# A routed feed-forward kernel: loads that wait for all sends, roots behind the places, and low halves moved to GpSimd

## The chip, the cores and the metric

The kernel runs on one core of a Trainium2 chip. Its time is the device time of one launch in microseconds. Instructions run on TensorE (matrix products), VectorE, ScalarE, GpSimd and SyncE; SyncE only issues DMAs here. ScalarE and GpSimd issue a few DMAs of their own. The engines run side by side and wait for each other through semaphores only.

## The reference, cut to what matters

Four layers follow one another on `x` of 4 × 1024 tokens of 256 numbers; each adds its result to `x`:

```python
x = x + _L0_xattn_ref(_layernorm(x), ctx, W, b)            # attention to 77 context rows
x = x + _L0_ffn_ref(_layernorm(x), w_router, w1, b1, w2, b2)   # 8 experts, the best 2 of each token
x = x + _L1_xattn_ref(ctx, ctx, _layernorm(x), Wk, Wv, bv, Wq, bq, Wo, bo)
x = x + _L1_ffn_ref(_layernorm(x), w_gate, w_up, w_down)   # quantised to integers and to -1, 0, 1
...
logits = xf @ w_router
probs = softmax(logits)
topk_w, topk_idx = top_k(probs, 2)
h = gelu(einsum('te,ieh->tih', xf, w1) + b1)
out = einsum('tih,ihe->tie', h, w2) + b2
out = sum(out * weights, axis=1)                            # weights: topk_w at topk_idx, else 0
```

The change lies in the second layer: in how the tokens are brought to their experts.

## The kernel before, in words

**Routing stage.** The 4096 tokens go through in eight parts of 512 (`PARTS`), as a software pipeline of twelve periods (`PERIODS`). Each engine has one loop over the periods, and `AT1` says in which period after its loading a part reaches each step. A part is loaded into `xa`, its statistics are taken (`stats1`), and the reciprocal square roots follow (`rstds`, a chain of thirteen small VectorE instructions for one or two layer norms at once, ended by the semaphore `roots`). ScalarE normalises (`norm1`), TensorE transposes (`turn1`), makes scores, and after ScalarE's exponentials (`exps1`) and the transposed probabilities (`probsT_out`) the attention product (`attend1`); VectorE adds it to `xa` (`x1`). Then come the second layer norm (`stats2`, the same `rstds`, `norm2`), the router (`logits`, `gate_max`, `gate_exps`, `picked_experts`), the count of tokens ahead (`ranks` on TensorE) and `places`, which writes into `x_slot` the row in the DRAM tensor `sent` to which each token goes, once for each of its two experts.

A row of `sent` holds the normalised token as two 16-bit floats, a high one and a low one, then its expert weights and its number. ScalarE makes the high part of `rows` (`rows_cast`), VectorE the low part (`low_rows`). GpSimd writes the token numbers (`numbered`) and sends the part with eight indirect DMAs (`send`, each of 128 rows); `rows_sent` counts what has landed. `rows` has two buffers, so `rows_cast` waits for the sends of two parts earlier.

Beside this the experts' weights are split in two 16-bit halves. 32 pieces of 128 × 1024 numbers are loaded through a ring of four buffers (`stage`), four in a period. For each, ScalarE makes the high half (`high_half`), and VectorE or GpSimd the low one (`low_half`): VectorE for the first two of a period, GpSimd for the last two. A low half frees its buffer (`low_done`) for the load of four pieces later.

**Blocks.** After the last part VectorE makes the tables (`block_row`, `block_expert`, semaphore `tables`): the rows of each expert are cut into blocks of 256, 39 in all. The last block of an expert may be only partly filled; a DMA of zero rows (`pads`, from `zrow`) fills the rest of it, one for each expert, at `pad_row`. For each block SyncE loads the rows by a transposing DMA (`load_block`) and the tails (`load_meta`); TensorE multiplies with the first weights (`widen_block`), ScalarE applies gelu, VectorE splits the result, TensorE multiplies with the second weights (`narrow_block`), and GpSimd adds the result to the tokens with an indirect DMA. The blocks are sorted by the time at which they fill. The third and fourth layer run in the same loop, in units of 256 tokens, beside the blocks, and after them in a tail whose order is written out by hand.

**Names that the change touches.** On SyncE, `load_block(0)` stands behind this:

```python
PADS, WHOLE = (0, 1, 2, 3), 3 * PARTS // 4
...
for s in range(2):
    sp.wait_ge(rows_sent[s], SENT // PARTS * WHOLE)
sp.wait_ge(tables, 1)
```

So the first loads wait for the sends of six of the eight parts; the waits for all the sends and pads stand in the block loop (once ahead of block 16's load, once at block 6 ahead of the transposing loads of the fourth layer's weights). The pads are issued by SyncE in the first four turns of the block loop. On VectorE the order within a period is `stats2`, `stats1`, `max1`, `rstds`, `places`, `low_rows`, two `low_half`, `gate_max`, `picked_experts`, `x1`. On GpSimd it is `numbered`, `send`, then two `low_half`. On ScalarE it is `xT2_out`, `rows_cast`, two `high_half`, `exps1`, `norm1`, `gate_exps`, `probsT_out`, a `high_half`, `norm2`, `xT1_out`, the last `high_half`.

Of the kernel before, what the change touches and what calls it, by code (L numbers as in the profile page):

```python
# [32 lines left out]
E, TOP, H = 8, 2, 1024  # L33
# [4 lines left out]
PARTS = TILES // TJ  # L38
# [18 lines left out]
PERIODS = PARTS + 4  # L57
TILE0 = FIRST + 5
SUMS, MEANS, QUANTS, TURNS = (0, 1, 2), 3, (3, 4, 5), 6
PADS, WHOLE = (0, 1, 2, 3), 3 * PARTS // 4  # L60
STEPS = TILE0 + TILES + 2
TAIL = NBLK - TILE0 - 1
LATE, LATE_DOWN = 14, 23
# [30 lines left out]
def build(nc, x, ctx_in, w0, b0, wr, w1, b1, w2, b2, wk, wv, bv, wq, bq, wo, bo, wg, wu, wd, out):  # L94
# [7 lines left out]
    with ExitStack() as keep:  # L102
# [3 lines left out]
        def sem(name):  # L106
            return keep.enter_context(nc.semaphore(name))

        def pair(name):

            return [sem(f"{name}{s}") for s in range(ST)]
# [157 lines left out]
        rows_sent = pair("rows_sent")  # L269
# [6 lines left out]
        zeros_made, count_mm, tables, pads_sent = sem("zeros_made"), sem("count_mm"), sem("tables"), sem("pads_sent")  # L276
# [21 lines left out]
        SENT = 16 * TJ * TOP * PARTS // 2  # L298

        def part_at(n, stage_name):

            u = n - AT1[stage_name]
            return u if 0 <= u < PARTS else None
# [21 lines left out]
        def unit_at(n, stage_name):  # L326

            k, rest = divmod(n - FIRST - AT[stage_name], PER)
            return k if not rest and 0 <= k < UNITS else None

        def tile_at(n):

            return n if 0 <= n < TILES else None
# [40 lines left out]
        def block_rows(rows_ap, row):  # L374
            return rows_ap[bass.ds(row, BLK), :].rearrange("(h p) c -> p h c", p=P)
# [28 lines left out]
        def pads(eng, experts):  # L404

            eng.wait_ge(zeros_made, 1)
            eng.wait_ge(pads_placed, 1)
            for e in experts:
                row = eng.value_load(pad_row[0:1, e:e + 1], min_val=0, max_val=E * REGION - BLK)
                eng.dma_start(block_rows(sent, row), zrow[:]).then_inc(pads_sent, 16)  # L410
# [3 lines left out]
        def _(sp):  # L414
# [45 lines left out]
                        load_piece(4 * part_at(n, "weights") + q)  # L460

            sp.wait_ge(b2_saved, 32)
            for s in range(2):
                sp.wait_ge(rows_sent[s], SENT // PARTS * WHOLE)
            sp.wait_ge(tables, 1)

            def load_block(n):

                row = sp.value_load(block_row[0:1, n:n + 1], min_val=0, max_val=VOID)
                sp.dma_start_transpose(out=bxT[n % ST][:].bitcast(U16), in_=sent[bass.ds(row, BLK), 0:2 * D])\  # L470
                  .then_inc(bx_in[n % ST], 16)

# [59 lines left out]
            for n in range(NBLK):  # L532
                if unit_at(n, "load") is not None:
                    load_x2(unit_at(n, "load"))
                if tile_at(n - TILE0 - 1) is not None:
                    turned_inner(n - TILE0 - 1)
                if unit_at(n, "store") is not None:
                    output(unit_at(n, "store"))
                if 0 < n < NBLK - 1:
                    load_meta(n + 1)  # L540
                if n + 1 in SUMS:
                    tern_in_piece(2 * SUMS.index(n + 1))
                    tern_in_piece(2 * SUMS.index(n + 1) + 1)
                if n + 1 in QUANTS:
                    tern_in_piece(6 + 2 * QUANTS.index(n + 1))
                    tern_in_piece(6 + 2 * QUANTS.index(n + 1) + 1)
                if n in QUANTS:
                    tern_out_piece(2 * QUANTS.index(n))
                    tern_out_piece(2 * QUANTS.index(n) + 1)
                if n + 4 == 4 * WHOLE - 8:  # L550
                    for s in range(2):
                        sp.wait_ge(rows_sent[s], SENT)
                    sp.wait_ge(pads_sent, 16 * E + 16)
                if n + 4 < NBLK:
                    sp.wait_ge(hid_mm, PAIRS * (n + 3))
                    load_block(n + 4)
                if unit_at(n, "turn_xq") is not None:
                    turned_integers(unit_at(n, "turn_xq"))
                if n in PADS:
                    pads(sp, range(2 * PADS.index(n), 2 * PADS.index(n) + 2))  # L560
                if n == TURNS:
                    for s in range(2):
                        sp.wait_ge(tern_saved[s], 16 * 3)
                        sp.wait_ge(rows_sent[s], SENT)
                    sp.wait_ge(pads_sent, 16 * E + 16)
                    for w, turned in enumerate((wgT, wuT, wdT)):
                        sp.dma_start_transpose(out=turned[:], in_=tern_rows[w]).then_inc(tern_back, 16)
            load_x2(15)
# [21 lines left out]
        def _(pool):  # L590
# [56 lines left out]
            for n in range(PERIODS):  # L647
                more, u = part_at(n, "halves"), part_at(n, "send")
                if u is not None:
                    numbered(u)  # L650
                    send(u)
                if more is not None:
                    for q in range(2, 4):
                        low_half(4 * more + q)

            o = Order(pool, pool_order3)
# [41 lines left out]
        def _(act):  # L698
# [142 lines left out]
                    high_half(4 * more + 3)  # L841

            act.wait_ge(tables, 1)

            def gelu_pair(n, p, e):
# [206 lines left out]
        def _(dve):  # L1053
# [6 lines left out]
            def step(instruction):  # L1060
                o.did(instruction)
                o.sync()
# [18 lines left out]
            def rstds(n):  # L1081

                one, two = part_at(n, "stats1"), part_at(n, "stats2")
                if one is None and two is None:
                    return
                if one:
                    dve.wait_ge(ln1, one)
                if two:
                    dve.wait_ge(ln2, two)
                of = slice(0 if one is not None else 1, 2 if two is not None else 1)  # L1090
                ve, y, t, off = (nt[:, i, of, :] for i in (0, 1, 3, 4))
                shape = [P, of.stop - of.start, TJ]
                step(v.scalar_tensor_tensor(ve, mv[:, of, :, 1], LN_EPS, ones[:, 0:1].unsqueeze(2).to_broadcast(shape),  # L1093
                                            ALU.add, ALU.mult))
                step(v.scalar_tensor_tensor(t.bitcast(I32), ve.bitcast(I32), 1, nothing[:, 0:1].unsqueeze(2).to_broadcast(shape),
                                            ALU.logical_shift_right, ALU.bitwise_or))
                step(v.scalar_tensor_tensor(y.bitcast(I32), t.bitcast(I32), -1.0, guess[:, 0:1].unsqueeze(2).to_broadcast(shape),
                                            ALU.mult, ALU.add))
                for _ in range(3):
                    step(v.scalar_tensor_tensor(t, y, -0.5, y, ALU.mult, ALU.mult))  # L1100
                    step(v.tensor_tensor(t, t, ve, ALU.mult))
                    step(v.scalar_tensor_tensor(y, t, 1.5, y, ALU.add, ALU.mult))
                v.scalar_tensor_tensor(off, mv[:, of, :, 0], -1.0, y, ALU.mult, ALU.mult).then_inc(roots, 1)
# [22 lines left out]
            def low_half(q):  # L1126

                which = stage_piece(q)[1]
                hi, lo = ((w1h, w1l), (w2h, w2l))[which]
                dve.wait_ge(high_done[q % STAGES], q // STAGES + 1)  # L1130
                v.tensor_tensor(lo[:, weight_at(q), :], staged(q), hi[:, weight_at(q), :], ALU.subtract)\  # L1131
                 .then_inc(low_done[q % STAGES], 1)
# [74 lines left out]
            for n in range(PERIODS):  # L1207
                if part_at(n, "stats2") is not None:
                    stats2(part_at(n, "stats2"))
                if n and part_at(n, "stats1") is not None:  # L1210
                    stats1(part_at(n, "stats1"))
                if part_at(n, "max1") is not None:
                    max1(part_at(n, "max1"))
                if n:
                    rstds(n)
                if part_at(n, "places") is not None:
                    places(part_at(n, "places"))
                if part_at(n, "low_rows") is not None:
                    low_rows(part_at(n, "low_rows"))
                if part_at(n, "halves") is not None:  # L1220
                    low_half(4 * part_at(n, "halves"))
                    low_half(4 * part_at(n, "halves") + 1)
                if part_at(n, "gate_max") is not None:
                    gate_max(part_at(n, "gate_max"))
                if part_at(n, "picks") is not None:
                    picked_experts(part_at(n, "picks"))
                if part_at(n, "x1") is not None:
                    x1(part_at(n, "x1"))
                o.clear()
# [674 lines left out]
```

## Time and profile before

| | us |
|---|---|
| median of 3 runs | 808.24 |
| lowest and highest | 807.85 and 809.13 |
| the profiled execution | 808.26 |
| its span, first to last instruction | 806.5 |
| busy: TensorE, VectorE, ScalarE, GpSimd | 701.5, 560.2, 512.8, 347.4 |
| first product of the first block starts at | 201.35 |

The profile is of one execution; its instants count from the start of the span. Busy time is the sum of the times of an engine's instructions; a share of the span says little where stages differ, so the stages are read one by one. In lists of instructions "[0.82 <-ACT ...]" behind a line means that the engine stood idle 0.82 us just before it, and what ended that.

### The profile page before, as it was taken

The page shows a single profiled execution, that of the slowest core. Times are in us where ns is not written, and L with a number is a line of the kernel's source. Part 1 is how long each engine was busy: PE and PEld are TensorE (multiplying, and loading weights), DVE is VectorE, ACT ScalarE, POOL GpSimd, SP SyncE.
Part 4 walks back from the last instruction along what each step waited for, and adds up shares of the span by engine and source line. Part 5 has one row for each costly group of instructions (what it writes and reads, how often), then busy time and mean ns, then how long its engine had stood idle before and what let it go on. Part 6 is the DMA issues. An engine that isn't in the chain of part 4 may idle for free.

```text
span 806.5 us, 18251 instructions
## 1 busy us (share of the span) xinstructions
PE 701.5 (87%) x5240; PEld 562.0 (70%) x5240; DVE 560.2 (69%) x1661; ACT 512.8 (64%) x992; POOL 347.4 (43%) x638
## 2 busy tenths in 40 slices
PE   5686767661999999999999999999999999997665
PEld 4555656551888888888887887887888888884322
DVE  3659888863566544365778778778778778777884
ACT  4677566530435633555877877877877877875865
POOL 1332667777133322454544544534534535535310
PEclk9796555555999999999999999999999999999777
DMA  7646577233669773433344434444444435434233
GB/s 253 192 143 219 186 221 229 100 122 115 163 159 205 174 130 64 68 42 61 62 80 73 81 73 74 80 74 76 84 69 76 91 62 81 73 48 74 59 65 79
DMA packets 154574, 88.31 MB, mean 109 GB/s; under 512 B 104924, under 2 KB 149615, under 8 KB 154481
## 3 DMA queue, kind: packets, MB, share of 16 engines
q1 hardware_dynamic: 139889, 67.95, 34.3%
q0 software_dynamic: 14304, 18.92, 13.8%
q8 instruction: 50, 0.82, 0.4%
q14 instruction: 43, 0.35, 0.2%
q10 hardware_dynamic: 288, 0.27, 0.1%
HBM read 33.50 MB, written 31.32 MB: 80 GB/s over the span
## 4 chain that ended last, share of the span: by engine, by line
PE 67%; DVE 13%; POOL 5%; issue 5%; ACT 5%; DMA 4%; SPq 1%; ACTq 0%; DVEq 0%; POOLq 0%
PE ps L1493 65%; POOL sent L643 3%; PE ps L1496 2%; DMA sent<-rows,x_slot 2%; DVE stat L1067 2%; POOL x_rows L671 1%; DMA xa<-in_x 1%; DVE hm L1355 1%; ACT xn L725 1%; DVE xa L1116 1%; ACT w1h L716 1%; ACT pr L756 1%; DMA stage<-in_L_ffn_w 1%; DVE w1l L1131 1%; DVE nt L1093 1%
## 5 line engine op out<-in xcount | busy, mean ns | idle before, releaser
L671 POOL DMA_INDIRECT x_rows<-by,meta x78 | 125.8, 1613 | 281.0 <-ACT by L864 248.7
L1493 PE MATMUL ps<-bxT,w1h 128*128 128x256 f16 x1248 | 208.5, 274 | 7.9 <-issue 7.9
L1493 PE MATMUL ps<-bxT,w1l 128*128 128x256 f16 x624 | 171.0, 274 | 0.0
L1493 PE MATMUL ps<-w2h,hidh 128*128 x624 | 170.5, 273 | 0.0
L1493 PE MATMUL ps<-w2l,hidh 128*128 x624 | 170.1, 273 | 0.0
L1493 PE MATMUL ps<-w2h,hidl 128*128 x624 | 170.1, 273 | 0.0
L853 ACT ACTIVATE hid<-ps,bcols 128x256 f32<-128x256 f32 x312 | 127.4, 469 | 50.0 <-PE ps L1493 48.0
L1269 DVE CAST hidh<-hid 128x512 f16<-128x512 f32 x156 | 69.4, 445 | 104.5 <-ACT hid L853 55.6
L1493 PEld LDWEIGHTS ps<-bxT,w1h 128*128 x1248 | 121.2, 98 | 29.4 <-issue 8.0
L1271 DVE TENSOR_TENSOR hidl<-hid,hidh 128x512 f16<-128x512 f32 x156 | 108.0, 692 | 5.4
L643 POOL DMA_INDIRECT sent<-rows,x_slot x64 | 70.4, 1100 | 40.2 <-DVE x_slot L1177 21.4
L1493 PEld LDWEIGHTS ps<-w2h,hidh 128*128 128x128 f16 x624 | 61.7, 99 | 12.4
L1493 PEld LDWEIGHTS ps<-bxT,w1l 128*128 x624 | 61.5, 98 | 7.4
L1493 PEld LDWEIGHTS ps<-w2l,hidh 128*128 128x128 f16 x624 | 61.1, 98 | 7.7
L1493 PEld LDWEIGHTS ps<-w2h,hidl 128*128 128x128 f16 x624 | 61.1, 98 | 7.1
L864 ACT ACTIVATE by<-ps,meta 128x256 f32<-128x256 f32 x78 | 32.3, 463 | 44.4 <-PE ps L1493 44.4
L626 POOL TENSOR_TENSOR w2l<-stage,w2h 128x1024 f16<-128x1024 f32 x16 | 33.9, 2133 | 54.3 <-ACT w2h L716 54.3
L901 ACT ACTIVATE xn<-xe_all,nt 128x255 f32<-128x255 f32 (+1 forms) x64 | 34.9, 592 | 34.0 <-POOL nt L683 33.1
L1493 PE MATMUL ps<-wuT,xqT 128*128 128x512 bf16 x128 | 40.9, 406 | 13.1 <-DVE w1h L1347 6.5
L1496 PE MATMUL ps<-ident,xn 128*128 128x128 f32 x192 | 37.7, 353 | 14.1 <-ACT xn L725 5.1
L678 POOL TENSOR_TENSOR nt<-nt 128x2 f32<-128x2 f32 x96 | 40.3, 420 | 22.3 <-DVE nt L1285 17.3
L1496 PEld LDWEIGHTS ps<-ident,xn 128*128 128x128 f32 x192 | 31.0, 186 | 21.6 <-ACT xn L725 7.9
(201 smaller groups left out, 1283.2 us busy)
## 6 DMA issues: line engine op xcount, KB each, us to landing
stage<-in_L_ffn_w SPq DMA_DIRECT2D x32, 512.0 KB, 5.6
xa<-in_x SPq DMA_DIRECT2D x8, 512.0 KB, 4.6
x_rows<-xa SPq DMA_DIRECT2D x8, 512.0 KB, 6.3
xe_all<-x_rows SPq DMA_DIRECT2D x16, 256.0 KB, 2.9
out<-xe_all SPq DMA_DIRECT2D x16, 256.0 KB, 2.4
sent<-zrow SPq DMA_DIRECT2D x9, 265.0 KB, 2.6
xe_all<-in_L_ffn_w_gate SPq DMA_DIRECT2D x4, 512.0 KB, 5.1
xe_all<-in_L_ffn_w_up SPq DMA_DIRECT2D x4, 512.0 KB, 5.0
```

The costliest lines, as they stand in the source:

```text
L626: g.tensor_tensor(lo[:, weight_at(q), :], staged(q), hi[:, weight_at(q), :], ALU.subtract)\
L643: g.indirect_dma_start(sent, bass.IndirectOffsetOnAxis(x_slot[s][:, n:n + 1], 0), rows[s][:, n // TOP, :], None).then_inc(rows_sent[s], 16)
L671: g.indirect_dma_start(x1_rows, bass.IndirectOffsetOnAxis(tail_ids(meta[n % 2][:], U32)[:, h, :], 0), by[:, h, :], None, compute_op=ALU.ad ...
L678: step(g.tensor_tensor(t, y, y, ALU.mult))
L853: last = a.activation(hid[nth % 2][:, c, :], ps[:, nth % 3, c * BLK:(c + 1) * BLK], ACT.Gelu_apprx_tanh, bias=bcols[:, bass.ds(e * KH + (3 ...
L864: last = a.activation(by[:, h, :], by_ps[:, h, :], ACT.Copy, scale=tail_f32(meta[n % 2][:])[:, h, bass.ds(e, 1)])
L901: last = a.activation(dst[:, j, 0:width], src[:, j, 0:width], ACT.Identity, bias=numbers[:, 4, j:j + 1], scale=numbers[:, 1, j:j + 1])
L1067: last = v.bn_stats(stat[:, j, :], src[:, j, :])
L1269: o.did(v.tensor_copy(hidh[:, c, :], hid[nth % 2][:]))
L1271: v.tensor_tensor(hidl[:, c, :], hid[nth % 2][:], hidh[:, c, :], ALU.subtract).then_inc(hid_split, 1)
L1493: return nc.tensor.matmul(out_, lhsT, rhs, start=first, stop=last)
L1496: return nc.tensor.matmul(out_, in_, identity, start=True, stop=True, is_transpose=True)
```

## The change

All waits for sends and pads move to the front of the first block load, and with them the pads: experts 0 to 3 on SyncE, 4 to 7 on ScalarE, each ahead of the wait for `tables`. In VectorE's period `rstds` moves from ahead of `places` to behind the low half. Of a period's four low halves VectorE makes the first and GpSimd the other three.

```diff
-PADS, WHOLE = (0, 1, 2, 3), 3 * PARTS // 4
...
             sp.wait_ge(b2_saved, 32)
-            for s in range(2):
-                sp.wait_ge(rows_sent[s], SENT // PARTS * WHOLE)
+            pads(sp, range(0, E // 2))
             sp.wait_ge(tables, 1)
 
             def load_block(n):
 
                 row = sp.value_load(block_row[0:1, n:n + 1], min_val=0, max_val=VOID)
+                if n == 0:
+                    sp.wait_ge(pads_sent, 16 * E + 16)
+                    for s in range(2):
+                        sp.wait_ge(rows_sent[s], SENT)
                 sp.dma_start_transpose(out=bxT[n % ST][:].bitcast(U16), in_=sent[bass.ds(row, BLK), 0:2 * D])\
                   .then_inc(bx_in[n % ST], 16)
...
-                if n + 4 == 4 * WHOLE - 8:
-                    for s in range(2):
-                        sp.wait_ge(rows_sent[s], SENT)
-                    sp.wait_ge(pads_sent, 16 * E + 16)
                 if n + 4 < NBLK:
                     sp.wait_ge(hid_mm, PAIRS * (n + 3))
                     load_block(n + 4)
...
-                if n in PADS:
-                    pads(sp, range(2 * PADS.index(n), 2 * PADS.index(n) + 2))
                 if n == TURNS:
                     for s in range(2):
                         sp.wait_ge(tern_saved[s], 16 * 3)
-                        sp.wait_ge(rows_sent[s], SENT)
-                    sp.wait_ge(pads_sent, 16 * E + 16)
...
                 if more is not None:
-                    for q in range(2, 4):
+                    for q in range(1, 4):
                         low_half(4 * more + q)
...
+            pads(act, range(E // 2, E))
             act.wait_ge(tables, 1)
...
-                if n:
-                    rstds(n)
                 if part_at(n, "places") is not None:
                     places(part_at(n, "places"))
                 if part_at(n, "low_rows") is not None:
                     low_rows(part_at(n, "low_rows"))
                 if part_at(n, "halves") is not None:
                     low_half(4 * part_at(n, "halves"))
-                    low_half(4 * part_at(n, "halves") + 1)
+                if n:
+                    rstds(n)
```

## Rows read from the trace of the kernel before

**Rows 1.** Windows: busy us and instructions (x) by engine, clock, DMA share, GB/s.

```profile
120.00:140.00 20.00, 15.09 (x65) 13.79 (x65) 16.73 (x68) 13.29 (x26) 14.00 (x12) 0.50 0.71 223
...
400.00:600.00 200.00, 200.00 (x1648) 161.53 (x1646) 155.62 (x419) 153.83 (x298) 95.94 (x224) 1.00 0.45 77
```

**Rows 2.** The chain around the first block: start us, us, what.

```profile
194.10 0.19 DVE block_row L1258
...
195.71 1.37 SPq L470
...
198.42 1.79 DMA b_rows<-b_halves
...
201.35 13.75 PE ps L1493 x106
```

**Rows 3.** GpSimd's timeline in the routing stage: start us, us, line, operation.

```profile
82.39 1.89 POOL L643 DMA_INDIRECT sent<-rows,x_slot  x1 [6.73 <-DVE x_slot L1177]
...
120.64 1.73 POOL L643 DMA_INDIRECT sent<-rows,x_slot  x1 [3.22 <-DVE x_slot L1177]
122.67 1.94 POOL L643 DMA_INDIRECT sent<-rows,x_slot  x1 [0.30 <-issue]
124.91 0.97 POOL L643 DMA_INDIRECT sent<-rows,x_slot  x1 [0.30 <-issue]
...
132.29 4.21 POOL L626 TENSOR_TENSOR w2l<-stage,w2h 128x1024 f16<-128x1024 f32 x2
...
171.65 0.99 POOL L643 DMA_INDIRECT sent<-rows,x_slot  x1 [1.91 <-DVE x_slot L1177]
...
183.10 0.99 POOL L643 DMA_INDIRECT sent<-rows,x_slot  x1 [0.87 <-POOL rows L634]
...
194.19 0.99 POOL L643 DMA_INDIRECT sent<-rows,x_slot  x1 [0.87 <-POOL rows L634]
...
203.15 0.97 POOL L643 DMA_INDIRECT sent<-rows,x_slot  x1 [0.30 <-issue]
```

**Rows 4.** The chain: the last send of a part, from issue to landing.

```profile
131.30 5.83 DMA sent<-rows,x_slot
...
181.09 2.47 DMA sent<-rows,x_slot
```

**Rows 5.** DMA issues of the page: the pads, KB each, us to landing.

```profile
sent<-zrow SPq DMA_DIRECT2D x9, 265.0 KB, 2.6
```

**Rows 6.** VectorE's timeline in the periods 3 to 6: start us, us, line, operation.

```profile
61.55 0.15 DVE L1093 SCALAR_TENSOR_TENSOR nt<-mv,ones 128x8 f32<-128x8 f32 x1
...
73.15 1.66 DVE L1116 SCALAR_TENSOR_TENSOR xa<-ps,rinv,xa 128x256 f32<-128x256 f32 x4
...
110.49 1.66 DVE L1116 SCALAR_TENSOR_TENSOR xa<-ps,rinv,xa 128x256 f32<-128x256 f32 x4 [1.88 <-PE ps L1493]
...
116.29 1.08 DVE L1093 SCALAR_TENSOR_TENSOR nt<-mv,ones 128x8 f32<-128x8 f32 x1
...
119.69 0.21 DVE L1173 TENSOR_TENSOR prod<-hot,ps 128x64 f32<-128x64 f32 x1
...
121.41 2.35 DVE L1131 TENSOR_TENSOR w1l<-stage,w1h 128x1024 f16<-128x1024 f32 x2
```

**Rows 7.** Timelines of ScalarE and TensorE: high halves, then `norm1` to the attention product.

```profile
26.55 1.06 ACT L716 ACTIVATE w1h<-stage 128x1024 f16<-128x1024 f32 x1 [1.16 <-DMA stage<-in_L_ffn_w]
...
61.82 1.06 ACT L716 ACTIVATE w1h<-stage 128x1024 f16<-128x1024 f32 x1 [0.24 <-DMA stage<-in_L_ffn_w]
...
121.93 2.07 ACT L725 ACTIVATE xn<-xa,nt 128x255 f32<-128x255 f32 x4
...
124.25 0.57 ACT L764 ACTIVATE prT<-ps 77x512 f32<-77x512 f32 x1
...
124.05 1.97 PE L1496 MATMUL ps<-ident,xn 128*128 128x128 f32 x8 [0.82 <-ACT xn L725]
125.81 3.62 PE L1493 MATMUL ps<-ctx_sb,prT 77*128 77x256 f32 x8
```

## The prediction

> **What bounds the kernel now.** I read the windows first [rows 1]. In the expert blocks TensorE has work nearly without a gap, and at the upper of its two levels (2.4 GHz): 200 of 200 us between 400 and 600. What happens beside it there costs nothing. So I look for two things: when the first block starts, and what sets that moment. In the routing stage before it (to about 201 us) no engine is full: between 120 and 140 us VectorE works 16.7 of 20 us, TensorE 15.1, GpSimd 14.0, ScalarE 13.3, with a granted clock of 0.50, TensorE's lower level (1.2 GHz). That is a pipeline set by its chains of waits.
>
> The chain around the first block [rows 2] goes: VectorE writes `block_row` (194.10), SyncE issues the transposing load of block 0 (195.71), then the meta load, then `b2_rows` (198.42, landing in 1.79), and the first block product starts at 201.35. The reader is to see what is not in it: GpSimd's sends of the last part. They start at 194.19 and the eighth is issued at 203.15 [rows 3], after the first product. The kernel before can start so early because `load_block(0)` waits for the sends of only six parts of eight.
>
> I write s(u) for the start of the first send of part u. Before: s(0) = 82.39, s(2) = 120.64, so 19.1 us a period; then s(5), s(6), s(7) = 171.65, 183.10, 194.19 [rows 3]. The last distance, 11.09, is GpSimd alone: eight sends and the numbering, back to back.
>
> **Part one: the first load waits for every row and pad.** The wait on `rows_sent` now takes in part 7. Its last send is issued at s(7) + 8.96 [rows 3]. A send landed 2.47 us after its issue where nothing else loads, and 5.83 where weights load beside it [rows 4]; in this place only the pads move, so I take 2.47, and 5.83 as the upper bound. SyncE then needs about 0.5 us from the end of the wait to the issue (the address is read ahead of the wait now; from the end of `block_row` to the issue it was 1.4 us [rows 2]; bounds 0.1 and 1.4). From that issue to the first product it is 201.35 − 195.71 = 5.64, the same instructions in the same order [rows 2]. Together s(7) + 8.96 + 2.47 + 0.5 + 5.64 = s(7) + 17.57, against s(7) + 7.16 before: **+10.4 us** at equal s(7), bounds +10.0 and +14.7.
>
> The pads move from four places in the block loop to a place ahead of the wait for `tables`, four on SyncE's queue and four on ScalarE's. Behind them on both engines stands that wait. `pad_row` is written ahead of `block_row` in the same VectorE sequence that ends at 194.3, and GpSimd still sends for 9 us after that, so eight pads with 2.6 us each from issue to landing [rows 5] are hidden by the sends: zero. Without that cover they would cost that landing, 2.6. Taking them out of the block loop, and the mid-loop wait with them, gains zero: TensorE has no gap there [rows 1].
>
> **Part two: roots behind the places, low halves three to one.** Now s(7) has to be followed. In a period of before, VectorE does `x1`, two statistics and a maximum (110.49 to 116.29: 5.80), the roots, then places and low rows (119.69 to 121.41: 1.72), then two low halves (2.35 for both, so about 1.15 each) [rows 6]. The low rows are an instruction of the same size, 1.15, which leaves 0.57 for the places. The roots took 3.40, of which 0.93 is their first instruction held up: 1.08 us where it takes 0.15 elsewhere [rows 6], while GpSimd makes its low halves (the pair after the sends, as at 132.29 [rows 3]). So 2.47 without it.
>
> The new order takes the roots out of the way of the places, so a send can start 2.47 us earlier, and some 0.9 more where they were held up. But `norm1` waits for the roots, and TensorE's transposes, the attention product and the next `x1` wait for `norm1`. The roots now come after the places and low rows (1.72) and one low half (1.15). The loop from `x1` to the next `x1` becomes 5.80 + 1.72 + 1.15 + 2.47, then 0.1 to ScalarE, 2.12 from `norm1` to the transposes (121.93 to 124.05), 1.76 to the product (125.81), and 3.66 for it with its hand-over [rows 7]. Sum 18.8 us. ScalarE's `probsT_out` (0.57 [rows 7]) fits under the transposes.
>
> GpSimd's own cycle: 11.09 + three low halves of 2.10 (4.21 for two [rows 3]) = 17.4, plus what VectorE's low rows and low halves cost the sends: one send took 1.94 us against 0.97 for the next [rows 3] while a low half ran, and the first is lengthened likewise by the low rows. With one low half fewer I count 0.76 for the first send alone, bounds 0 and 1.7. So 18.15, bounds 17.4 and 19.1. Likeliest period: 18.8, against 19.1. What VectorE saves (one low half, 1.15) is eaten by the roots' new place.
>
> The first periods have no places yet, so there only the later roots count. Period 0: piece 1 of the weights is now made low by GpSimd, 2.1 instead of 1.1 us; its stage buffer is free some 0.7 us later, and so comes the load for which ScalarE waits until 26.55 [rows 7]: +0.7. Period 3: the roots stood at 61.55 [rows 6]; now 61.55 + 0.7 + 1.15 + 1.15 = 64.5. GpSimd's added low half starts when ScalarE's high half is done (61.82 + 1.06 + 0.7 [rows 7]) and runs to 65.8; the first root instruction is held until then, as rows 6 show of it, and the roots end at about 68.2. With 0.1 + 2.12 + 1.76 + 3.66 behind them `x1` starts at 75.85, not 73.15: +2.7 (bounds +0.7 and +4). From there s(0) = 82.39 + 2.7 − 2.47 = 82.6. Three periods of 18.8: s(3) = 139.0. Then there are no more pieces or new statistics, and GpSimd's cycle decides: s(4) = 157.2. Period 8 runs on from the low rows at about 156.4: 1.15, roots 2.47, three small gate steps at the roots' 0.19 each, 0.57 copy, 3.66 product, `x1` with one of the statistics and no maximum (about 3.55 of the 5.80), places and hand-over 0.87: s(5) = 169.3. Then 11.45 and 11.09 as before [rows 3]: s(7) = 191.8, **−2.4 us**.
>
> The rule that speaks to the held root: the Trainium skill (SBUF — State Buffer, "Who interferes with whom") says that a VectorE instruction with two SBUF inputs and a GpSimd one that reads SBUF share a read port, and that the second to start waits until the first is done. Row 116.29 agrees for the first root, by 0.93 us; the page would hold up every root, since all have two such inputs. By the rows the sum has one hold of 1.3 us in period 3; by the page it would have the same, and one more of up to 2.1 in period 1, where setup products run on beside it.
>
> **Sum.** The block stage and the tail keep their length, so the time moves with the first product: +10.4 − 2.4 = +8.0. The profiled execution took 808.26 us (span 806.5), the median of the runs is 808.24: 808.3 + 8.0 = **816.3 us**.
>
> **Rivals.**
> *Faster: the routing stage catches up.* If TensorE is granted its upper level in this stage, transposes and product take half of 5.4 us, the `x1` loop falls to 16.1, and GpSimd's floor of 17.4 sets the period. With no early loss, s(0) = 79.9; with the upper level already in period 3, 2.7 less, 77.2. Then 77.2 + 4 × 17.4 + 3 × 11.09 = 180.1, first product at 197.6, time 804.6 (807.3 from s(0) = 79.9). It decides only if s(7) falls below 194.2 − 10.4 = 183.8. For it: idle gaps on all engines; against it: the granted 0.50. Chance 0.04 to end below 806.6, and 0.05 to end within 0.2% of no change.
> *GpSimd's cycle sets all periods, and nothing is lost early.* Period 18.15 and s(0) from 79.9 to 81.5: s(7) = 185.8 to 187.4, 810 to 812. For it: 18.15 is close to 18.8. Chance 0.13.
> *The weights' ring becomes the wait.* GpSimd frees piece 1's buffer only after its sends, about 11 us later in the period than VectorE did; ScalarE needs the next load there ahead of `exps1` and `norm1`. I find 2 us in hand. If the load is longer by the 3.4 us that sends show under traffic [rows 4], each of four periods loses up to 1.4 and more where loads queue: 822 to 824. The same price follows if three low halves run on into the roots of every period, up to 2.1 each; that is what the page named above would make of it. Chance 0.13 for both.
> *The wait is hidden*: it would have to be over when `tables` come. The rows deny it, eight sends follow [rows 3]; it is inside the 0.05.
>
> **How the numbers follow.** My own case, 0.65, spans 813.5 to 820 (landing, contention, period 3). The range 811 to 822 takes in half of the GpSimd case and the near end of the ring case. About 0.2% (1.6 us) is what a measurement can tell from no change: faster 0.04, same 0.05, slower 0.91.
>
> **What the next profile would show.** Right: the first block product 17 to 18 us after the first send of part 7; SyncE's wait for the sends as what the start of the blocks hangs on; s(7) one to four us earlier than 194.19; periods of 18 to 19 us; a block stage of unchanged length. Wrong: a first product before 204 us, sends of successive parts more than 19.5 us apart, or ScalarE's high half waiting on a stage load in each period.

## The result and the profile after

| | us |
|---|---|
| after: median of 4 runs (lowest to highest) | 816.96 (816.51 to 819.25) |
| before, on the same chip: median of 4 runs | 808.68 (807.85 to 809.52) |
| ratio after to before, 95% interval | 1.0108 (1.0086 to 1.013) |
| the profiled execution of after, and its span | 817.21, 815.1 |

The change makes the kernel slower by 8.28 us (816.96 − 808.68); forecast were 8.0 and 816.3. I read the views of after in the order of the prediction. First the windows, as in [rows 1]:

```profile
120.00:140.00 20.00, 14.48 (x63) 13.29 (x64) 14.92 (x66) 14.50 (x34) 16.08 (x13) 0.50 0.66 221
...
400.00:600.00 200.00, 200.00 (x1646) 160.94 (x1645) 156.84 (x426) 155.44 (x297) 90.94 (x212) 1.00 0.44 76
```

The block stage is what it was: TensorE 200 of 200 us, clock 1.00. The routing stage is still at a granted 0.50 with no engine full. So the time must have gone where the blocks start. The chain there, to set beside [rows 2]:

```profile
201.22 3.47 DMA sent<-rows,x_slot
...
204.86 1.37 SPq L472
...
207.48 1.55 DMA b_rows<-b_halves
...
210.14 14.94 PE ps L1487 x116
```

What [rows 2] did not contain is now its head: the last send of the last part. SyncE's waits between 150 and 300 us have it too (us in total, times, longest):

```profile
SPq L471 <- DMA sent<-rows,x_slot: 7.1, 1, 7.1
```

The first block product starts at 210.14 instead of 201.35, +8.79. From there to the end it takes 817.21 − 210.14 = 607.07 us, against 808.26 − 201.35 = 606.91 before. The whole loss lies ahead of the first product.

GpSimd's timeline gives s(u), the start of the first send of a part, to set beside [rows 3]:

```profile
82.38 1.89 POOL L637 DMA_INDIRECT sent<-rows,x_slot  x1 [4.56 <-DVE x_slot L1172]
...
101.17 1.73 POOL L637 DMA_INDIRECT sent<-rows,x_slot  x1 [1.58 <-DVE x_slot L1172]
...
119.99 1.73 POOL L637 DMA_INDIRECT sent<-rows,x_slot  x1 [1.81 <-DVE x_slot L1172]
122.03 0.97 POOL L637 DMA_INDIRECT sent<-rows,x_slot  x1 [0.31 <-issue]
...
168.87 0.99 POOL L637 DMA_INDIRECT sent<-rows,x_slot  x1 [1.92 <-DVE x_slot L1172]
...
171.44 1.70 POOL L637 DMA_INDIRECT sent<-rows,x_slot  x1 [0.30 <-issue]
...
192.26 0.99 POOL L637 DMA_INDIRECT sent<-rows,x_slot  x1 [0.87 <-POOL rows L628]
```

The reader is to see periods of 18.8 us (101.17 to 119.99) in place of 19.1, and s(7) = 192.26 in place of 194.19. A send takes 0.97 as a rule (122.03), but the first of such a period 1.73, and the one at 171.44 1.70; the experiment with the roots between the places and the low rows shows why. The bracket tells who sets the period: GpSimd stands idle 1.6 to 1.9 us for VectorE's `x_slot`. VectorE's timeline, to set beside [rows 6]:

```profile
27.68 2.06 DVE L1090 SCALAR_TENSOR_TENSOR nt<-nt,nothing 128x4 int32<-128x4 int32 x1
...
44.07 2.08 DVE L1088 SCALAR_TENSOR_TENSOR nt<-mv,ones 128x8 f32<-128x8 f32 x1
...
63.54 2.08 DVE L1088 SCALAR_TENSOR_TENSOR nt<-mv,ones 128x8 f32<-128x8 f32 x1
...
75.61 1.66 DVE L1111 SCALAR_TENSOR_TENSOR xa<-ps,rinv,xa 128x256 f32<-128x256 f32 x4 [0.43 <-PE ps L1487]
...
94.43 1.66 DVE L1111 SCALAR_TENSOR_TENSOR xa<-ps,rinv,xa 128x256 f32<-128x256 f32 x4 [2.14 <-PE ps L1487]
...
103.09 0.16 DVE L1088 SCALAR_TENSOR_TENSOR nt<-mv,ones 128x8 f32<-128x8 f32 x1
...
113.25 1.66 DVE L1111 SCALAR_TENSOR_TENSOR xa<-ps,rinv,xa 128x256 f32<-128x256 f32 x4 [2.13 <-PE ps L1487]
...
119.55 0.17 DVE L1172 SCALAR_TENSOR_TENSOR x_slot<-ex,rk 128x8 uint32<-128x8 f32 x1
119.63 1.22 DVE L1119 TENSOR_TENSOR rows<-xn,rows 128x1024 f16<-128x1024 f32 x1
```

The loop from `x1` to `x1` is 113.25 − 94.43 = 18.82: it is the period. In the periods with sends the roots run unheld (103.09: 0.16); in each of the periods 1, 2 and 3 one root instruction is held up (2.06, 2.08 and 2.08).

### The profile page after: what moved, and what is told of

It reads as the page before. It is cut to its first block, busy times and chain, and to the rows that moved or that the text cites. A ratio compares the mean times of both kernels' runs of the same rounds, so it can differ in the third digit from the quotient of the medians.

```text
span 815.1 us, 18247 instructions
## 1 busy us (share of the span) xinstructions
PE 701.5 (86%) x5240; PEld 564.1 (69%) x5240; DVE 549.7 (67%) x1653; ACT 513.2 (63%) x992; POOL 362.0 (44%) x646
## 4 chain that ended last, share of the span: by engine, by line
PE 66%; DVE 14%; POOL 7%; issue 5%; ACT 5%; DMA 3%; SPq 1%; ACTq 0%; POOLq 0%; DVEq 0%
PE ps L1487 63%; POOL sent L637 4%; PE ps L1490 2%; DVE stat L1062 2%; ACT xn L719 1%; DVE w1l L1126 1%; POOL x_rows L665 1%; DMA xa<-in_x 1%; DVE hm L1349 1%; DMA sent<-rows,x_slot 1%; DVE xa L1111 1%; DVE rows L1119 1%; DVE nt L1088 1%; DVE nt L1096 1%; DVE nt L1097 1%
## 5 line engine op out<-in xcount | busy, mean ns | idle before, releaser
L637 POOL DMA_INDIRECT sent<-rows,x_slot x64 | 66.9, 1045 | 31.3 <-issue 17.1
L1487 PEld LDWEIGHTS ps<-w2h,hidh 128*128 128x128 f16 x624 | 61.7, 99 | 12.4
```

The costliest lines, as they stand in the source:

```text
L637: g.indirect_dma_start(sent, bass.IndirectOffsetOnAxis(x_slot[s][:, n:n + 1], 0), rows[s][:, n // TOP, :], None).then_inc(rows_sent[s], 16)
L1487: return nc.tensor.matmul(out_, lhsT, rhs, start=first, stop=last)
```

## The experiments

Each run was timed beside the kernel before on the same chip, whose median was 808.1 in the first group of four, 807.15 in the second and 807.45 in the third. "Product" is the start of the first block product.

### The two parts of the change, each alone

The waits and pads as in the changed kernel, with the old order and two low halves each:

```diff
+                if n:
+                    rstds(n)
                 if part_at(n, "places") is not None:
                     places(part_at(n, "places"))
...
+                    low_half(4 * part_at(n, "halves") + 1)
-                if n:
-                    rstds(n)
...
-                    for q in range(1, 4):
+                    for q in range(2, 4):
```

> Only the waits and the pads are as in the changed kernel; roots and low halves stay as before. My theory (the wait for the last sends costs some 10.5 us, the new order gives back about 2): the first send of part 7 stands at 194.2 as before, the first block product 17.6 to 17.9 us after it, at 212, time 819.0 to 819.5, ratio 1.013. Rival, the new order gives nothing: same time as the changed kernel, 817. Rival, the order was what cost and the wait is hidden: 809.

Measured: 819.36 us, ratio 1.0137 (1.0122 to 1.0153). The chain:

```profile
202.44 5.11 DMA sent<-rows,x_slot
...
213.03 12.03 PE ps L1488 x90
```

From s(7) = 193.49 to the product it takes 19.54 us, against the 7.16 of before: at equal s(7) the waits and pads cost 12.4 us in this trace, 2 more than the +10.4 of the forecast. The landing alone is 5.11 − 2.47 = 2.64 more; the steps behind it are a little shorter than forecast.

The other part alone: the new order and three low halves on GpSimd, waits and pads as before (the last two hunks of the change and the `range(1, 4)`).

> Only the order of the roots and the split of the low halves are changed; waits and pads are as before. My theory: the first block hangs on the tables again, which the changed kernel had at 192.6 against 194.3, so the first product stands at 199.7 and the time is 807.0, 1.7 below the kernel before (ratio 0.998). Rival, the new order is of no use: 808.7. Rival, the new order costs: above 810.

Measured: 808.14 us, ratio 1.0001 (0.9992 to 1.001). That is no change; the gain that was expected did not come. The chain:

```profile
193.24 0.18 DVE block_row L1257
...
201.12 23.95 PE ps L1492 x195
```

Its s(7) is 192.19, two us ahead of before, but `block_row` stands at 193.24, only 0.86 ahead of 194.10 [rows 2], and the product at 201.12, 0.23 ahead. With the old waits the blocks hang on the tables and not on the sends, and the tables follow VectorE's last gate steps, which the new order moves less; and from `block_row` to the product it took 7.88 us here, against 7.25 before. Undoing the waits and pads thus takes back the whole loss.

### Which of the two waits it is

All sends awaited ahead of `tables`, the pads back in the block loop, the rest as changed:

```diff
-            pads(sp, range(0, E // 2))
+            for s in range(2):
+                sp.wait_ge(rows_sent[s], SENT)
             sp.wait_ge(tables, 1)
...
-                if n == 0:
-                    sp.wait_ge(pads_sent, 16 * E + 16)
-                    for s in range(2):
-                        sp.wait_ge(rows_sent[s], SENT)
```

> The changed kernel, but with the pads left in the block loop on SyncE as before; the first load waits for all sends. My theory, the eight early pads are hidden under the sends: same time as the changed kernel, 817, and the last send lands 2.5 us after its issue instead of 3.5, which would be worth 1 us at most (816). Rival, the pads' traffic in front of the first load is part of the cost: 814 or less.

Measured: 817.5 us, ratio 1.0115 (1.0099 to 1.0131).

```profile
201.32 2.47 DMA sent<-rows,x_slot
...
205.28 1.36 SPq L470
...
210.66 14.43 PE ps L1492 x112
```

Without the pads beside it the last send lands in 2.47, the value taken from [rows 4]. The address is read behind the wait here, so the load is issued 205.28 − 203.79 = 1.49 us after the landing, where the changed kernel needs 204.86 − 204.69 = 0.17; that eats the gain.

The mirror of it: pads in front and awaited, but of the sends only six parts, as before.

```diff
                     for s in range(2):
-                        sp.wait_ge(rows_sent[s], SENT)
+                        sp.wait_ge(rows_sent[s], SENT // PARTS * WHOLE)
```

(The waits for all sends stand at block 16 and block 6 again.)

> The changed kernel, but its first load waits for the sends of six parts as before, and for all pads, which stay in front. This takes away the cover of the pads. My theory: SyncE has issued its four pads at about 196.4 instead of waiting for the tables at 192.6, and they land 2.6 us later, so the first product comes some 4 to 5 us later than with the new order and the old waits: 204 to 205, time 811 to 812. The rest of the way to 817 is the wait for the sends. Rival, the pads are the main cost of the change: 815 or more. Rival, pads cost nothing even uncovered: 807.

Measured: 817.21 us, ratio 1.0109 (1.0091 to 1.0127). The expectation fell: without any wait for the last part, nothing was gained. The chain, SyncE's waits, and the DMA share of the 40 slices from 186 to 212 us with the pads' rows (KB each, median us to landing):

```profile
195.74 9.51 DMA sent<-zrow
...
210.65 14.39 PE ps L1492 x111
```

```profile
SPq L473 <- DMA sent<-zrow: 7.9, 1, 7.9
```

```profile
DMA  5050504179999999999989999998100099020089
...
sent<-zrow ACTq DMA_DIRECT2D x4, 265.0 KB, 6.3
sent<-zrow SPq DMA_DIRECT2D x4, 265.0 KB, 6.5
```

The last pad takes 9.51 us from issue to landing; the median in the block loop was 2.6 [rows 5]. The slices show what goes on meanwhile: eight pads of 265 KB are 2.1 MB, and together with the sends they hold the DMA engines at a share of 0.7 and more for twenty slices of 0.65 us. In the changed kernel's own trace the pads are in somewhat earlier (first and last issue of SyncE's four, then the landings of all eight):

```profile
L409 SPq DMA_DIRECT2D sent<-zrow x4: 372/376/403, 190.6 to 196.0; - x4
...
DMA to landing us min/median/max: 3.4/5.3/7.0
```

The last pad is issued at 196.0 and none takes over 7.0 us, so all are in at 203.0, 1.7 us ahead of the last send (204.69). So two waits of nearly one length lie on top of each other: the sends end at 204.69 in the changed kernel, the pads at 203.0 there and at 205.25 here. Taking away either one leaves the other.

### Where the roots stand

The roots stay behind the low halves, but VectorE makes two of them again (`low_half(4 * part_at(n, "halves") + 1)` ahead of `rstds`, `range(2, 4)` on GpSimd):

> The changed kernel with the low halves shared two to two again; the roots stay behind them. My theory, the loop from one x1 to the next sets the period and a low half on VectorE lies in it: the period grows from 18.8 to 19.95 us, while the early loss shrinks (no held root in period 3, s(0) at 81.5): s(7) at about 195, time 819 to 820. Rival, GpSimd's cycle sets the period: it falls by 2.1 us, s(7) at 186 to 188 and 812 to 814.

Measured: 823.07 us, ratio 1.021 (1.0189 to 1.0231), 3 us above what was expected. The ordinary period is 19.9 to 20.1, as expected. But s(7) is 196.13, a microsecond late, and the last send landed in 4.87 where the theory had 2.5. One period takes 22.75: VectorE's timeline has in it

```profile
111.75 4.90 DVE L1162 TENSOR_TENSOR snap<-snap,both 128x8 bf16<-128x8 bf16 x1
```

an instruction of 0.16 us elsewhere, which lasts until GpSimd's pair of low halves ends (112.40 + 4.22 = 116.62). Why it did not get through in the 0.65 us ahead of that pair, while a send was being issued, stays open.

The roots ahead of the places as before, but three low halves on GpSimd:

```diff
+                if n:
+                    rstds(n)
                 if part_at(n, "places") is not None:
                     places(part_at(n, "places"))
...
-                if n:
-                    rstds(n)
```

> The changed kernel with the roots ahead of the places again; GpSimd keeps three low halves. By the rule on the shared read port the first root is held until GpSimd's third low half ends, 17.2 us after the start of the sends; roots, places and hand-over take 3.3 more: a period of 20.5 us, s(7) near 199, time 823 to 824. Rival, a root is not held by a whole low half: period 18.2 to 19.1, s(7) at 190 to 194, time 815 to 819.

Measured: 824.8 us, ratio 1.0221 (1.0207 to 1.0235); periods of 20.2 us. VectorE and GpSimd:

```profile
94.90 4.15 DVE L1088 SCALAR_TENSOR_TENSOR nt<-mv,ones 128x8 f32<-128x8 f32 x1
99.08 0.17 DVE L1090 SCALAR_TENSOR_TENSOR nt<-nt,nothing 128x8 int32<-128x8 int32 x1
```

```profile
94.82 4.20 POOL L620 TENSOR_TENSOR w2l<-stage,w2h 128x1024 f16<-128x1024 f32 x2
```

The first root begins 0.08 us after GpSimd's pair of low halves and ends with it. With three low halves on GpSimd the roots cannot keep their old place without that price.

The roots between the places and the low rows, all else as changed:

```diff
                     places(part_at(n, "places"))
+                if n:
+                    rstds(n)
                 if part_at(n, "low_rows") is not None:
...
-                if n:
-                    rstds(n)
```

> The changed kernel with the roots between places and low rows. My theory: the loop over x1 loses the low rows and the low half (2.3 us) and falls to 16.5, so that GpSimd's cycle of 18.15 sets the period, and in the first periods nothing is lost: s(0) at 80.6, s(7) near 188, first product near 206, time 812 to 814. Rival, VectorE's x1 loop does not set the period: same as the changed kernel, 817. Rival, the pads' drain sets the start whatever the sends do: pads follow the tables, which come about 3 us earlier, 814.

Measured: 809.81 us, ratio 1.0033 (1.0021 to 1.0045): 2 us better than expected. GpSimd's timeline, and the low rows on VectorE:

```profile
114.90 0.99 POOL L637 DMA_INDIRECT sent<-rows,x_slot  x1 [0.87 <-POOL rows L628]
116.20 0.97 POOL L637 DMA_INDIRECT sent<-rows,x_slot  x1 [0.30 <-issue]
...
132.14 1.00 POOL L637 DMA_INDIRECT sent<-rows,x_slot  x1 [0.87 <-POOL rows L628]
```

```profile
116.42 1.22 DVE L1119 TENSOR_TENSOR rows<-xn,rows 128x1024 f16<-128x1024 f32 x1
```

The period is 132.14 − 114.90 = 17.24, and the bracket names GpSimd's own numbering: GpSimd now sets the period. The send takes 0.99 where the changed kernel's first send takes 1.73. The difference is the low rows' place: in the changed kernel they run from 119.63 to 120.85 and the send starts at 119.99; 120.85 + 0.97 = 121.82, and it ended at 121.72. The send at 171.44 there also starts inside low rows (171.06 to 172.29) and takes 1.70. With the roots between, the low rows start at 116.42, inside a send that has begun at 116.20, and that send keeps its 0.97. In these rows it counts which of the two starts first.

### The order of the first loads

The load of `b2_rows`, for which TensorE waits, issued ahead of block 0's load instead of behind its meta load; all else as changed:

```diff
+            sp.dma_start(b2_rows[:], b2_halves).then_inc(b2_back, 16)
             load_block(0)
...
-            sp.dma_start(b2_rows[:], b2_halves).then_inc(b2_back, 16)
```

> The changed kernel with the load of b2_rows issued ahead of the first block load instead of behind it. After the change the block load is issued at 204.9 and the first product starts at 210.1, 1.1 us after b2_rows land. My theory: TensorE then waits only for the transposing load, which lands 3.2 to 3.4 us after its issue, so the first product starts at 208.2 to 208.5 and the time is 815 to 815.4. Rival: TensorE's own preparation sets the start, not b2_rows: 817.

Measured: 816.41 us, ratio 1.0123 (1.0106 to 1.014). In the trace the product follows the block's issue after 209.17 − 205.78 = 3.39 instead of 5.28, the 1.9 us expected; but the last send landed in 4.72 here, and the median, above the 815 to 815.4 expected, doesn't resolve a gain against the changed kernel.

### The order kept, the waits undone

The waits and pads of before, the roots between, three low halves on GpSimd:

> The kernel before with the roots between places and low rows and three low halves on GpSimd; waits and pads as before. With that order the tables were ready at 184.0 in the run above, against 194.1 before, so the first product stands 7.1 to 7.7 us later, at 191.3 to 191.9, and the time is 798 to 799. Rival, what held for the order of the changed kernel (tables 1 us earlier, no gain in time): the sends that still run collide with the first loads and weigh more, 803 or above.

Measured: 799.39 us, ratio 0.9891 (0.9875 to 0.9906). The chain:

```profile
184.25 0.19 DVE block_row L1257
...
192.05 24.05 PE ps L1492 x189
```

`block_row` stands at 184.25, some ten us ahead of before, and the product at 192.05: the tables, unlike in the order of the change, follow the sends' gain. And the same with `b2_rows` ahead:

> As the run before it, and the load of b2_rows stands ahead of the first block load. If TensorE then waits only for the transposing load (3.4 us from issue to first product, not 5.3), the first product comes 1.9 us earlier: 796 to 797. Rival, the load of b2_rows has no part in it: same as the run before it.

Measured: 797.79 us, ratio 0.9869 (0.9854 to 0.9884), the lowest median of all. The interval overlaps that of the run before it, so the step between the two is not clear of noise; in the trace the product follows the block's issue after 192.22 − 187.90 = 4.32 us, against 192.05 − 185.86 = 6.19 there. It keeps the waits of before for six parts; whether six suffice for every routing was not examined here.

All sends awaited ahead of the first load, the pads in the block loop, the roots between, `b2_rows` ahead:

> The wait for all sends in front of the first load, as in the changed kernel; the pads in the block loop, as before; roots between places and low rows; b2_rows first. Without the pads' drain the last send should land 2.5 us after its issue (193.1 + 2.5), the first product follow 0.2 + 3.4 us later, at 199.2, and the time be 806, 2 us below the kernel before. Rival, the landing of the last send takes 3.5 to 5 us without the pads too: 807 to 809.

Measured: 806.79 us, ratio 0.999 (0.9981 to 0.9999). The chain:

```profile
193.87 2.45 DMA sent<-rows,x_slot
...
196.92 3.20 DMA bxT<-sent
200.26 24.81 PE ps L1493 x201
```

Its blocks hang on all sends as those of the changed kernel do (s(7) = 184.92, the last landing at 196.32), and it pays for that with what the routing stage gains by the roots' place.

The changed kernel once more:

> The changed kernel once more, on the chip of the three runs beside it: ratio 1.010 to 1.012. It is the yardstick for the others, and shows in a second trace how much the landing of the last send (3.5 us) and the first product (210.1) vary.

Measured: 817.6 us, ratio 1.0115 (1.01 to 1.0131), which is 10.15 us above the kernel before on that chip.

```profile
202.54 4.28 DMA sent<-rows,x_slot
...
212.27 12.78 PE ps L1487 x96
```

In its trace the first sends stand at s(0) = 83.70 and s(7) = 193.59, the last send landed in 4.28 and the product stood at 212.27: one trace of this kernel differs from another by 2 us in this place.

## Why the prediction was right

The forecast was 816.3 from +10.4 (the wait) and −2.4 (the order); the sum of its steps, each beside what the trace of after shows:

| step | predicted | measured |
|---|---|---|
| `x1` of part 2, after the held root of period 3 | 75.85 | 75.61 |
| s(0) | 82.6 | 82.38 |
| loop from `x1` to `x1` | 18.8 | 18.82 |
| s(3) and s(4) | 139.0, 157.2 | 138.82, 156.77 |
| s(5) and s(7) | 169.3, 191.8 | 168.87, 192.26 |
| last send issued after s(7) | 8.96 | 201.22 − 192.26 = 8.96 |
| its landing | 2.47 | 3.47 |
| landing to the load's issue | 0.5 | 204.86 − 204.69 = 0.17 |
| issue to the first product | 5.64 | 210.14 − 204.86 = 5.28 |
| first product after s(7) | 17.57 | 17.88 |

The mechanism held: the last sends set the start of the blocks, the order gives back a part, and the block stage keeps its length. That +8.0 and the measured 8.28 lie so close is luck. The same kernel lost 10.15 us on another chip, and its second trace has s(0) 1.1 later than forecast, s(7) 1.8 later and the landing 1.8 longer.

**The first load's wait** is what the blocks hang on: the chain and SyncE's wait show it, and with the wait and the pads undone the loss is gone (808.14). The mis-sized term is the landing, 2.47. I had set the pads' traffic beside the last send at no cost. With pads in front the last send landed in 3.47, 5.11, 4.72, 4.66, 4.87, 4.45 and 4.28 us in seven runs, without them in 2.47 and 2.45. The bound of 5.83 held. In the profiled execution two smaller terms made up for 0.69 of the 1.00 (0.33 and 0.36 less). Why the landing scatters between 3.47 and 5.11 stays open.

**The pads.** "Hidden by the sends: zero" held for the wait on the pads, but by 1.7 us only, and not for their traffic, which is what lengthens the last send's landing. The text said that uncovered they would cost their landing, 2.6. That is wrong: with the pads awaited and the last sends not (though these still ran beside them), the product stood at 210.65, 9.5 us behind that of the new order with the old waits (201.12). [rows 5] shows pads issued two at a time, some eleven us from pair to pair, and I carried it to eight at once beside sends. It is not that the DMA engines were idle there: in that stretch of the kernel before, their share was 0.84 (a window as in [rows 1]).

```profile
227.00:265.00 38.00, 38.00 (x336) 31.88 (x335) 24.01 (x42) 17.61 (x36) 9.78 (x6) 1.00 0.84 202
```

The sum was right because the longer of two waits counts, not their sum.

**The order.** The period's forecast was right to 0.02 us, by the loop through `norm1`, `x1` and the roots; GpSimd's idle time ahead of each send for `x_slot` shows that its own cycle did not decide. That cycle's allowance of 0.76 for a lengthened send was right too (1.73 − 0.97). The steps from s(5) on were carried over from before, where the low rows also lengthen a send (172.95: 1.46; 185.67: 1.12). In the new order they lengthen it more (171.44: 1.70; 183.12: 1.74), 0.86 together. That, less the 0.4 by which s(5) came early, is why s(7) came at 192.26 and not 191.8. The −2.4 itself is not shown to a tenth. Six traces with the new order and the waits or pads in several forms have s(7) from 191.62 to 193.59, two with the old order 193.49 and 194.19: that is about 1.5 us on average, less than forecast. In time the waits alone lost 11.26 us against the kernel before on their chip, and the whole change 8.28 and 10.15: 1.1 to 3.0 given back, in which the scatter of the landing is contained. With the old waits the order gained nothing in time (808.14): the sum did not need it there, but I had expected it.

**The held root.** The first one in period 3 took 2.08 us where I had it held until 65.8; it ended at 65.62. That closeness is partly luck. The +0.7 of period 0 did not reach `x1` (that of part 1 stood at 54.05, against 54.31 before), so ScalarE's high half came at 61.55 and GpSimd's low half started 0.9 ahead of my time; but it began inside VectorE's low half and took 2.93 in place of 2.1:

```profile
62.68 2.93 POOL L620 TENSOR_TENSOR w1l<-stage,w1h 128x1024 f16<-128x1024 f32 x1 [3.60 <-ACT w1h L710]
```

The Trainium skill (SBUF — State Buffer, "Who interferes with whom") says that a VectorE instruction with two SBUF inputs contends with a GpSimd instruction that reads SBUF, and that the order of issue decides who is blocked. The trace agrees in the periods 1, 2 and 3: each held root (27.68, 44.07, 63.54) began behind a low half on GpSimd. The sum had only that of period 3, and the reckoning by the page one more in period 1; but the kernel before has a hold of 2.05 in period 1 too, so that one is not new, and the new one in period 2 stood in neither. The two in periods 1 and 2 cost nothing that shows at the end of period 2: `x1` of part 1 came 0.26 us ahead of before. The hold of 4.15 in the experiments fits the rule as well; that of 4.90 does not as it stands, since the instruction began 0.65 us ahead of GpSimd's pair.

**The rivals.** TensorE's upper level in the routing stage did not come (0.50). GpSimd's cycle as the period's limit did not come with this order; it did as soon as the roots stood between (17.24), its own cycle had then fallen below the 18.15 that I counted, since in those periods no send was lengthened any more. The price of low halves that run into the roots, 822 to 824, came near what was measured for the order that provokes it (824.8). The weights' ring did not become the wait: from period 4 on ScalarE's high halves did wait for stage loads, 1.46 us at the longest (at 119.43), but `norm1` behind that one still stood 2.82 us for the roots, and the kernel before has such waits of up to 1.48 (at 79.39).

## What to carry to other kernels

Before you take a wait away, ask which other wait ends just under it: here sends and pads ended within 2 us of each other in the trace of the changed kernel, taking away either alone was worth nothing, and both together 9 us. A landing time is a price only for the traffic beside which it was read. For a batch, divide its bytes by the rate that the traces show: 2.1 MB at the 181 to 349 GB/s of this stretch are 6 to 12 us as an estimate, not 2.6. Where an order of instructions forms a loop through several engines, look for the place that keeps the loop short without delaying what other engines wait for: moving the roots by two places took 1.6 us from every ordinary period, since the low rows and a low half left the loop and the low rows no longer lengthened a send. How much each of the two gave was not measured apart.

## What was not expected of the hardware

Eight DMAs of 265 KB each from two queues, beside indirect sends, took up to 9.51 us to land where two at a time took 2.6; the DMA share stood at 0.7 and more for 13 us, at 181 to 349 GB/s.

A VectorE instruction of some 0.16 us was held across two GpSimd instructions issued back to back (4.15 us beside a pair of 4.20, and 4.90): the boundary between the two did not let it in. In the kernel before one did get in at such a boundary:

```profile
22.46 4.21 POOL L626 TENSOR_TENSOR w2l<-stage,w2h 128x1024 f16<-128x1024 f32 x2 [18.16 <-ACT w2h L716]
```

```profile
24.07 0.54 DVE L1093 SCALAR_TENSOR_TENSOR nt<-mv,ones 128x4 f32<-128x4 f32 x1
24.64 2.05 DVE L1095 SCALAR_TENSOR_TENSOR nt<-nt,nothing 128x4 int32<-128x4 int32 x1
```

The first of these ended at 24.61, halfway through the pair, and the next was held until its end. What decides stays open.

An indirect DMA's issue on GpSimd took 0.97 us, but 1.70 to 1.74 when it began early inside a VectorE `TENSOR_TENSOR` on 128 × 1024 numbers, and 0.97 when it had begun ahead of it.
